# Three rounded products in place of one full product for Q and K of the first band, a new order in every step, and orders of their own for the first and last steps

### What does this kernel compute?

```python
h = _ln(x, g1, b1); h = jnp.roll(h, (-SS, -SS), axis=(1, 2)); xw = _win_part(h)   # 7x7 windows, shift 3
q, k, v = split(xw @ w_qkv + b_qkv)                       # 4 heads of 32
attn = softmax(einsum('whnd,whmd->whnm', q * HD ** (-0.5), k) + bias + MASK)
out = einsum('whnm,whmd->whnd', attn, v) @ w_proj + b_proj
x = shortcut + jnp.roll(_win_rev(out), (SS, SS), axis=(1, 2))
return x + jax.nn.gelu(_ln(x, g2, b2) @ w_fc1 + b_fc1, approximate=False) @ w_fc2 + b_fc2
```

### What was edited?

It does three things. Q and K of band 0 become `product(...)` of three fp32r matmuls, as band 1 had already; ACT rounds and DVE splits both bands, into tiles with a slot for each. The steady loop (iterations 4 to 123) has another order on every engine: `make_q` and `make_k` of band 0 stand together behind `make_out`, for instance, and the values of band 0 and 1 have changed places. Iterations before 4 and the last four are written out, each with an order of its own; the preparation of weights is spread over them with semaphores of its own, the mask is loaded by another queue, and the last step's store is cut in parts on two queues.

```diff
-        xT_hi = sb("xT_hi", [C, 1, BAND], F32R)
-        xT_lo = sb("xT_lo", [C, 1, BAND], F32R)
+        xT_hi = sb("xT_hi", [C, 2, BAND], F32R)
+        xT_lo = sb("xT_lo", [C, 2, BAND], F32R)
...
-        V_BANK, Q_BANK, K_BANK = (0, 1), (0, 0), (0, 0)
+        V_BANK, Q_BANK, K_BANK = (1, 1), (1, 0), (0, 0)
...
             def qk_product(k, bank, part, band):
                 made = qkvo_psum(bank)[:, 0:BAND]
-                if band == 0:
-                    return pe.matmul(made, wqk[:, part, :], xT[:, k % 2, 0, :, 0:N], start=True, stop=True)
-                return product(made, wqk_hi[:, part, :], wqk_lo[:, part, :], xT_hi[:, 0, :],
-                               xT_lo[:, 0, :])
+                return product(made, wqk_hi[:, part, :], wqk_lo[:, part, :], xT_hi[:, band, :],
+                               xT_lo[:, band, :])
...
+            for n in range(4, steps - 4):          # PE
...
+                make_hidden(7)
+                pe.wait_ge(k_copied[1], n + 1)
+                make_scores(1)
+                pe.wait_ge(gelu_done[4], n - 1)
+                transpose_tiles(xn1, 0, xT_made)
+                pe.wait_ge(gelu_done[7], n - 1)
+                make_out(1)
+                pe.wait_ge(xT_copied[0], n + 2)
+                make_out(0)
+                pe.wait_ge(xT_split[0], n + 2)
+                make_q(n + 1, 0)
+                make_k(n + 1, 0)
+                pe.wait_ge(out_added[0], n - 1)
+                transpose_tiles(xn2, 0, x2T_made)
+                pe.wait_ge(probs_normed[0], n + 1)
+                transpose_probs(0)
+                pe.wait_ge(xn2_ready[1], n)
+                transpose_tiles(xn2, 1, x2T_made)
+                pe.wait_ge(q_copied[0], n + 2)
+                make_values(n, 1)
+                pe.wait_ge(x2T_split[0], n)
+                make_hidden(0)
+                pe.wait_ge(x2T_split[1], n)
+                make_hidden(1)
+                pe.wait_ge(probsT_copied[0], 2 * (n + 1))
+                make_scores(0)
+                pe.wait_ge(probs_normed[1], n + 1)
+                transpose_probs(1)
+                pe.wait_ge(gelu_done[0], n)
+                make_hidden(2)
+                pe.wait_ge(gelu_done[1], n)
+                make_hidden(3)
+                pe.wait_ge(v_copied[1], n + 1)
+                attend(0)
...
+                attend(1)
+                pe.wait_ge(gelu_done[3], n)
+                make_hidden(5)
+                pe.wait_ge(gelu_done[2], n)
+                make_hidden(6)
...
+                make_q(n + 1, 1)
...
+                project(1)
...
+                project(0)
+                make_values(n + 1, 0)
+                pe.wait_ge(residual_added[1], n + 1)
+                transpose_tiles(xn1, 1, xT_made)
+                pe.wait_ge(q_copied[1], n + 2)
+                make_k(n + 1, 1)
+                pe.wait_ge(residual_added[0], n + 1)
+                make_hidden(4)
```

More of the change, by code:

```diff
@@ L234, in v_copy, with token_pieces @@
                     qkvo_psum(V_BANK[band])[0:rows, :])
-        def token_pieces(s, dram, img, tile):
+        def token_pieces(s, dram, img, tile, lo=0, hi=WIN, bands=(0, 1)):
             pieces = []
-            for band in range(BANDS):
+            for band in bands:
                 row = STEP_ROWS * s + WIN * band + SHIFT
@@ L294, in step @@
                     store((n - 2) // STEPS, (n - 2) % STEPS)
-            run_steps(step)
-            for s in range(STEPS):
+            store_last(sp, 1, (0,))
+            store_last(sp, 0, (0,))
+            for s in range(STEPS - 1):
                 sp.wait_ge(out_stored[s], dma_count(s, images - 1))
+            sp.wait_ge(out_stored[STEPS - 1], dma_count(STEPS - 1, images - 2) + 16 * 4 * len(ROLLED))
         @block.gpsimd
@@ L483, in _ @@
-            run_steps(step)
+            act.wait_ge(xT_made[0], 1)
+            copy_x(0, 0)
+            copy_x(0, 1)
+            act.wait_ge(xT_copied[1], 1)
+            round_x(0, 0)
+            round_x(0, 1)
+            act.wait_ge(k_made[0], 1)
+            copy_k(0)
+            act.wait_ge(q_made[0], 1)
+            copy_q(0)
+            act.wait_ge(q_made[1], 1)
+            copy_q(1)
+            act.wait_ge(k_made[1], 1)
+            copy_k(1)
+            copy_v()
+            copy_x(1, 1)
@@ new lines, in _ @@
+            copy_k(1)
+            act.wait_ge(fc1_made[7], 1)
+            gelu(7)
+            copy_v()
+            act.wait_ge(xT_made[0], 4)
+            copy_x(3, 0)
+            act.wait_ge(fc1_made[5], 1)
+            gelu(5)
+            exp(0)
+            act.wait_ge(scores_shifted[1], 3)
+            exp(1)
+            act.wait_ge(xT_copied[0], 4)
+            round_x(3, 1)
+            round_x(3, 0)
+            act.wait_ge(k_made[0], 4)
+            copy_k(0)
+            copy_probsT(2, 0)
@@ new lines, in _ @@
+            gelu(1)
+            copy_q(1)
+            act.wait_ge(fc1_made[5], 2)
+            gelu(5)
+            act.wait_ge(fc1_made[2], 2)
+            gelu(2)
+            act.wait_ge(xT_made[1], 5)
+            copy_x(4, 1)
+            act.wait_ge(fc1_made[6], 2)
+            gelu(6)
+            copy_k(1)
+            act.wait_ge(fc1_made[7], 2)
+            gelu(7)
+            act.wait_ge(fc1_made[4], 2)
+            gelu(4)
+            act.wait_ge(fc1_made[3], 2)
+            gelu(3)
@@ new lines, in _ @@
+            copy_o(1)
+            copy_o(0)
+            act.wait_ge(fc1_made[5], 3)
+            gelu(5)
+            gelu(6)
+            act.wait_ge(q_made[1], 5)
+            copy_q(1)
+            act.wait_ge(xT_made[1], 6)
+            copy_x(5, 1)
+            act.wait_ge(k_made[1], 5)
+            copy_k(1)
+            copy_v()
+            act.wait_ge(fc1_made[4], 3)
+            gelu(4)
+            act.wait_ge(fc1_made[7], 3)
+            gelu(7)
+            act.wait_ge(xT_made[0], 6)
@@ new lines, in _ @@
+            copy_x(5, 0)
+            exp(0)
+            act.wait_ge(xT_copied[0], 6)
+            round_x(5, 1)
+            act.wait_ge(scores_shifted[1], 5)
+            exp(1)
+            round_x(5, 0)
+            act.wait_ge(q_made[0], 6)
+            copy_q(0)
+            act.wait_ge(x2T_made[0], 4)
+            copy_x2(0)
+            copy_k(0)
+            act.wait_ge(x2T_made[1], 4)
+            copy_x2(1)
+            copy_probsT(4, 0)
+            act.wait_ge(fc1_made[0], 4)
+            gelu(0)
@@ new lines, in _ @@
+            act.wait_ge(fc1_made[1], 4)
+            gelu(1)
+            copy_probsT(4, 1)
+            act.wait_ge(fc1_made[3], 4)
+            gelu(3)
+            gelu(2)
+            act.wait_ge(o_made[1], 5)
+            copy_o(0)
+            copy_o(1)
+            act.wait_ge(fc1_made[5], 4)
+            gelu(5)
+            act.wait_ge(fc1_made[6], 4)
+            gelu(6)
+            act.wait_ge(q_made[1], 6)
+            copy_q(1)
+            for n in range(4, steps - 4):
+                act.wait_ge(xT_made[1], n + 3)
+                copy_x(n + 2, 1)
+                act.wait_ge(k_made[1], n + 2)
+                copy_k(1)
+                act.wait_ge(fc1_made[4], n)
+                gelu(4)
+                act.wait_ge(fc1_made[7], n)
+                gelu(7)
+                copy_v()
+                act.wait_ge(xT_made[0], n + 3)
+                copy_x(n + 2, 0)
+                act.wait_ge(xT_copied[0], n + 3)
+                round_x(n + 2, 0)
+                exp(0)
+                round_x(n + 2, 1)
+                act.wait_ge(scores_shifted[1], n + 2)
+                exp(1)
+                act.wait_ge(q_made[0], n + 3)
+                copy_q(0)
+                act.wait_ge(x2T_made[0], n + 1)
+                copy_x2(0)
+                copy_k(0)
+                act.wait_ge(x2T_made[1], n + 1)
+                copy_x2(1)
+                copy_probsT(n + 1, 0)
+                act.wait_ge(fc1_made[0], n + 1)
+                gelu(0)
+                act.wait_ge(fc1_made[1], n + 1)
+                gelu(1)
+                copy_probsT(n + 1, 1)
+                act.wait_ge(fc1_made[3], n + 1)
+                gelu(3)
+                gelu(2)
+                act.wait_ge(o_made[1], n + 2)
+                copy_o(1)
+                copy_o(0)
+                act.wait_ge(fc1_made[5], n + 1)
+                gelu(5)
+                act.wait_ge(gelu_loaded, n)
+                load_gelu_table()
+                act.wait_ge(fc1_made[6], n + 1)
+                gelu(6)
+                act.wait_ge(q_made[1], n + 3)
+                copy_q(1)
@@ new lines, in _ @@
+            act.wait_ge(xT_made[1], steps - 1)
+            copy_x(steps - 2, 1)
+            act.wait_ge(k_made[1], steps - 2)
+            copy_k(1)
+            act.wait_ge(fc1_made[4], steps - 4)
+            gelu(4)
+            act.wait_ge(fc1_made[7], steps - 4)
+            gelu(7)
+            act.wait_ge(gelu_loaded, steps - 4)
+            load_gelu_table()
+            act.wait_ge(xT_made[0], steps - 1)
```

(319 more changed lines are left out.)

1277 lines of the change are left out of this document (936 added, 341 removed).

### Where does the old version spend its time?

One profiled execution on the slowest core, in us unless ns is written; L12 is line 12 of the kernel. 1 busy time (PEld: TensorE's weight loads), 2 busy tenths in 40 slices (PEclk: granted clock), 3 DMA queues, 4 the chain that ended last, 5 costly groups with the idle time before them and its releaser, 6 DMA issues.

```text
span 2972.7 us, 119245 instructions
## 1 busy us (share of the span) xinstructions
PE 2932.2 (99%) x51984; PEld 2726.2 (92%) x51984; DVE 2578.3 (87%) x7463; ACT 2260.8 (76%) x4482; POOL 1299.7 (44%) x775
## 2 busy tenths in 40 slices
PE   6999999999999999999999999999999999999998
PEld 5999999999999999999999999999999999999997
DVE  7888888888888888888888888888888888888885
ACT  4777777777777777777777777777777777777775
POOL 3444444444444444444444444444444444444442
PEclk8999999999999999999999999999999999999999
DMA  2111111111111111111111111111111111111110
GB/s 52 41 35 40 35 40 35 40 37 38 37 38 40 35 40 36 41 35 40 35 40 35 40 36 40 36 39 40 35 39 37 40 35 40 35 40 35 40 24 23
DMA packets 217569, 111.77 MB, mean 38 GB/s; under 512 B 15094, under 2 KB 216790, under 8 KB 217046
## 3 DMA queue, kind: packets, MB, share of 16 engines
q1 hardware_dynamic: 215523, 103.16, 13.6%
q10 hardware_dynamic: 1523, 1.01, 0.1%
HBM read 52.73 MB, written 51.38 MB: 35 GB/s over the span
## 4 chain that ended last, share of the span: by engine, by line
PE 97%; DVE 2%; ACT 0%; POOL 0%; issue 0%; DMA 0%; SPq 0%; POOLq 0%; DVEq 0%
PE psum L767 26%; PE psum L725 10%; PE psum L727 8%; PE psum L726 8%; PE psum L693 7%; PE psum L746 7%; PE psum L708 7%; PE psum L753 7%; PE psum L700 6%; PE psum L732 6%; PE psum L720 6%; DVE xn L530 0%; ACT hT L413 0%; DVE row_max L548 0%; DVE scores L545 0%
## 5 line engine op out<-in xcount | busy, mean ns | idle before, releaser
L317 POOL TENSOR_TENSOR rstd<-ve,minus_half 112x7 f32<-112x7 f32 x256 | 381.1, 1489 | 1076.6 <-DVE ve L525 1076.6
L767 PEld LDWEIGHTS psum<-wfc,hT 128*112 128x112 f32 x7168 | 799.1, 177 | 38.9 <-issue 19.3
L767 PE MATMUL psum<-wfc,hT 128*112 128x128 f32 x7168 | 803.4, 273 | 1.4 <-ACT hT L413 1.4
L413 ACT ACTIVATE hT<-psum,bias_h 128x392 f32<-128x392 f32 x1024 | 575.5, 608 | 246.1 <-PE psum L727 246.1
L313 POOL TENSOR_TENSOR probs<-probs,row_inv 128x784 f32<-128x784 f32 x256 | 388.9, 1520 | 570.9 <-DVE row_inv L559 564.2
L564 DVE TENSOR_TENSOR stream<-psum,stream 112x512 f32<-112x512 f32 (+1 forms) x512 | 307.2, 609 | 204.2 <-PE psum L753 183.3
L725 PE MATMUL psum<-x2T_hi,wfc_hi 128*128 128x392 f32 x1024 | 397.2, 388 | 2.8 <-DVE x2T_lo L575 1.3
L727 PE MATMUL psum<-x2T_lo,wfc_hi 128*128 128x392 f32 x1024 | 349.3, 341 | 0.3 <-issue 0.3
L726 PE MATMUL psum<-x2T_hi,wfc_lo 128*128 128x392 f32 x1024 | 348.5, 340 | 0.1
L395 ACT ACTIVATE x2T_hi<-psum 128x336 fp32r<-128x336 f32 (+1 forms) x256 | 127.2, 497 | 254.8 <-PE psum L700 254.8
L400 ACT ACTIVATE qd<-psum,bias_q,parity_one 128x392 f32<-128x392 f32 x512 | 316.0, 667 | 5.8 <-PE psum L727 3.8
(11 more groups left out here) (78 smaller groups left out, 5707.3 us busy)
## 6 DMA issues: line engine op xcount, KB each, us to landing
x_in<-in_x SPq DMA_DIRECT2D x224, 168.0 KB
out<-stream SPq DMA_DIRECT2D x224, 168.0 KB
x_in<-in_x SPq DMA_DIRECT2D x224, 17.5 KB
out<-stream SPq DMA_DIRECT2D x224, 17.5 KB
x_in<-in_x SPq DMA_DIRECT2D x224, 10.5 KB
out<-stream SPq DMA_DIRECT2D x224, 10.5 KB
x_in<-in_x SPq DMA_DIRECT2D x32, 96.0 KB
out<-stream SPq DMA_DIRECT2D x32, 96.0 KB
```

What stands on the lines that cost most here:

```text
L317: pool.tensor_tensor(rstd[:, :], ve[:, :], minus_half[:, :], ALU.pow).then_inc(ready, 1)
L413: act.activation(hT[:, chunk, band * BAND:(band + 1) * BAND], tok_psum(c)[:, 0:BAND], ACT.Gelu, bias=bias_h[:, chunk:chunk + 1]).then_inc( ...
L767: last = pe.matmul(tok_psum(h)[0:TOK, (t - t0) * C:(t - t0 + 1) * C], hT[:, chunk, t * TOK:(t + 1) * TOK], wfc2[:, chunk, :], start=chunk ...
```

### What were the times without the change?

| what | value |
|---|---|
| median of 3 runs (lowest, highest) | 2976.29 us (2975.44, 2977.2) |
| the profiled execution | 2974.32 us, its span 2972.7 us |
| busy: PE, DVE, ACT, POOL | 2932.2, 2578.3, 2260.8, 1299.7 us |
| PE share of the chain that ended last | 97% (DVE 2%) |
| granted TensorE clock, mean | 0.997 of full |
| DVE split of one band (L571), ACT rounding of one band (L390), means in 1400 to 1492 us | 558 ns, 523 ns |
| DVE subtraction for the hidden layer (L575), mean | 561 ns |

### Did it help?

| | before | after |
|---|---|---|
| median of 6 runs (lowest, highest) | 2975.86 us (2974.95, 2978.49) | 2950.56 us (2949.28, 2955.04) |
| profiled execution, its span | 2974.32, 2972.7 us | 2950.09, 2948.1 us |
| PE busy / DVE busy | 2932.2 / 2578.3 us | 2908.3 / 2647.9 us |

What follows compares the result with a forecast made beforehand. The prediction took PE to bound the steady part. 20 us from rounded Q and K of band 0 plus 10 us at the ends made 30 us, so 2946 us, with a range of 2925 to 2970 us.

Steps and rivals of the forecast that it cites:

- PE bounds the steady part: Steady loop: PE busy for all 92.00 us of 1400 to 1492 us, so only PE's own saving there counts.
- Q and K go from 1.34 to 1.18 us a step: Band 0's Q and K on PE, rounded back to back: 0.16 us less a step, about 20 us in 128 steps.
- DVE and ACT take the extra 0.56 and 0.52 us a step: Steady steps: DVE's added split and ACT's rounding still fit, DVE at 20.8 of about 22.6 us; PE's waits lose slack.
- the rival that the prediction named, DVE being late: Late residual additions or hidden-layer splits: PE waits 0.35 us a step, 45 us, giving 2991 us; slower by over 0.2%: 0.08.
- The ends give 10 us: First and last steps: earlier first products and own orders take a quarter to a third of PE's 40.5 us idle.
- The sum: Whole kernel: 20 us from Q and K plus 10 us from the ends, 30 us, giving 2946 us.

### Why was the prediction right, and where it missed?

The main cause of the 25.3 us is the rounding of Q and K of band 0. With these two put back to full fp32 products and everything else of the change kept, the kernel took 2973.73 us against 2976.47 us before and 2950.56 us with the change: 23 of the 25.3 us. Side by side, the two products take 1.15 us a step as rounded ones and 1.32 us as full ones.

- PE bounds the steady part, and its own time there is what counts. Right: it is busy for all of 1400 to 1492 us after, too, and waits for no other engine in 200 to 2800 us.
- Q and K go from 1.34 to 1.18 us a step, 20 us in all. Right, a little small: 1.15 us in the trace after, and 23 us when put back.
- DVE and ACT take the extra 0.56 and 0.52 us a step without making PE wait. Right in the new order: DVE is busy for 84.30 of 92 us, and no wait of PE in 200 to 2800 us names it. That this needs the right place for them was seen only in the rival that the prediction named, DVE being late. With the rounding put into the old order, which took further moves on PE and ACT, the kernel took 3055.97 us, and 3046.09 us with ACT's rounding put behind a GELU; in the second PE was held up by 0.50 us in each step of 23.25 us, by a ring of work through DVE with the split in it.
- The ends give 10 us, taken as a quarter to a third of PE's idle time there. Too much: 2.8 us up to iteration 4 and 4.2 us behind iteration 123, 7 us together. The last four steps put back to the steady order, with a few waits more, cost 7.5 us.
- The sum had no term for the new steady order, and this is where it fell short: "only what PE itself saves there counts", with PE's saving read from Q and K alone. Two terms of the order were missing. An undisturbed step fell by 0.25 us, not 0.16: 0.19 for Q and K and 0.06 for the order, as the step of 22.69 us with full products shows. Against that, the mean step is 0.11 us over the undisturbed one, 13 us in 120 steps, where before it was 0.01 us.

These 13 us are nearly all PE waiting for its own instructions. All 29 gaps of over 0.1 us in attention lie at multiples of 256 instructions from each other, within 1, 256 being what a packet of its instruction queue holds, and the packet had started 2.3 to 2.9 us before PE went on; with those just behind attention they make 11.2 us. With half as many matmuls in the scores ahead of attention, the same attention fell from 1.404 to 1.324 us in the mean, and the mean step to 0.01 us over the undisturbed one. By the Trainium skill, Runtime: NRT & Kernel Launch, section "Instruction fetch mechanics", crossing such a block is mostly hidden; in these traces it is so before, and after it is not where the scores stand just ahead of attention. The 25.3 us against the 30 us forecast are then: 23 us of rounding, 7 us of ends and 7 us of order, less 12 us more of long steps. That the time came within 5 us of the forecast is in part luck: the order's 7 us and the 12 us lost in long steps were both left out of the sum, and they have opposite signs.

What stays open is what sets off the transfer of a packet, and so how much work between the scores and attention would be enough. Late results shortly before attention (GELU, the copied probabilities) were not varied; they would not fall on a grid of 256 instructions, so at most the 2 us outside those gaps can be theirs. The bias added in place in PSUM was not tried by itself.

### What carries over to other kernels?

Read a product's price start to start, put it back alone to see its share, and look at the mean step beside the most frequent one: a difference is time that no busy share shows. On a full PE, look at how close runs of many small matmuls stand: here 128 instructions in 0.88 us, ending 2.0 us ahead of 256 in 1.3 us, cost 0.1 us a step. Where one can be made of fewer and wider ones, both its own time and the supply gain; the wider forms timed here gave another result than the block's, so a right one has still to be found. An operation added to an engine with idle time is free only off the ring that sets the step: the same 0.5 us of DVE cost nothing in one order and lay in the ring that set a step of 23.25 us in another. And rounded products pay most side by side: two of them took 1.15 us, and 1.25 us when apart.

### What did the runs show of the hardware that was not expected?

- PE's instructions come in packets of 256. An attention of 256 instructions in 1.32 us, 2.0 us behind 128 in 0.88 us, took up to 2.04 us. All 29 gaps in it stood where a packet ended, behind the 72nd of its 128 matmuls, and the next packet had started 2.3 to 2.9 us before the gap's end.
- One rounded matmul of 128x392 took 0.18 us from start to start, where others of its kind stood ahead of it, and 0.26 to 0.28 us as the first of a run; a full fp32 product took 0.66 to 0.67 us.
- Attention with 64 matmuls of 98 columns takes 0.94 us, with 128 of 49 columns 1.32 us.
- In the last 124 us with the steady order at the end, the granted clock was 0.96, against 0.99 in the 113 us of the changed kernel, where PE idled for 7.9 us instead of 16.6 us.
